# A recurrence's step matrices from half angles, partly summed on TensorE, with 48 pairs of steps

**Profiler page.** How to read it: one execution, slowest core, us unless ns; L and a number is a source line. 1 busy time by engine, 2 the same in 40 slices (tenths; PEclk the granted TensorE clock), 3 DMA queues, 4 the chain that set the end, 5 groups by cost and what they waited for, 6 DMA issues and landing times.

```text
span 493.2 us, 7998 instructions
## 1 busy us (share of the span) xinstructions
PE 358.6 (73%) x2351; PEld 300.6 (61%) x2351; DVE 291.6 (59%) x1417; ACT 157.3 (32%) x322; POOL 232.2 (47%) x256
## 2 busy tenths in 40 slices
PE   4798100229561899999839979235999999999992
PEld 4553100114551688888627769224999999999991
DVE  3879999999987255544457248993343344334320
ACT  1189803241165111111124213462323323332320
POOL 4304387899303577777320001234455655555433
PEclk9699555558765699999958999855999999999997
DMA  8239000000040122222179950094223333233222
GB/s 242 43 96 221 1 0 1 1 8 25 0 136 17 54 78 76 82 73 80 49 234 298 295 143 1 1 162 128 37 51 49 54 52 52 44 57 48 39 25 24
DMA packets 37900, 37.95 MB, mean 77 GB/s; under 512 B 7530, under 2 KB 34014, under 8 KB 37858
## 3 DMA queue, kind: packets, MB, share of 16 engines
q1 hardware_dynamic: 26342, 21.91, 17.8%
q0 software_dynamic: 9312, 14.03, 14.0%
q10 hardware_dynamic: 2204, 1.49, 1.1%
HBM read 27.06 MB, written 10.37 MB: 76 GB/s over the span
## 4 chain that ended last, share of the span: by engine, by line
PE 39%; DMA 22%; DVE 19%; POOL 8%; issue 7%; ACT 3%; POOLq 1%; SPq 0%; DVEq 0%; ACTq 0%
DMA out<-reg,idxs 16%; PE bank L1717 11%; PE bank L1676 7%; PE bank L1691 3%; DVE bank L1094 2%; DVE reg L1087 2%; PE bank L1852 2%; PE bank L1703 2%; PE bank L1695 2%; DMA xn_rows<-gate 2%; DMA con<-in_consts 2%; PE bank L1758 2%; PE bank L1662 1%; DVE st L992 1%; PE bank L1887 1%
## 5 line engine op out<-in xcount | busy, mean ns | idle before, releaser
L1717 PE MATMUL bank<-reg 128*128 (+1 forms) x558 | 105.7, 335 | 1.5 <-DVE reg L1353 0.7
L1717 PEld LDWEIGHTS bank<-reg 128*128 128x128 f32 (+1 forms) x558 | 90.0, 191 | 11.9 <-issue 8.0
L668 POOL DMA_INDIRECT out<-reg,idxs x31 | 49.4, 1593 | 62.5 <-DMA out<-reg,idxs 35.4
L652 POOL DMA_INDIRECT reg<-xn_rows,idxs x62 | 60.6, 978 | 31.5 <-issue 19.6
L1364 DVE TENSOR_SCALAR reg<-bank,gs 128x192 f32<-128x192 f32 x31 | 12.9, 418 | 87.8 <-PE bank L1717 87.8
L1691 PE MATMUL bank<-xTs,xT 128*128 128x128 f32 x372 | 48.0, 280 | 0.0
L863 ACT ACTIVATE reg<-bank 128x384 f32<-128x384 f32 x31 | 15.2, 491 | 100.4 <-PE bank L1695 100.4
L1691 PEld LDWEIGHTS bank<-xTs,xT 128*128 128x128 f32 x372 | 45.2, 196 | 0.4 <-DVE xTs L1339 0.4
L1094 DVE TENSOR_REDUCE bank<-reg 128x6 f32<-128x24 f32 x320 | 44.3, 184 | 0.1
L1087 DVE TENSOR_TENSOR reg<-reg,bank 128x24 f32<-128x24 f32 x320 | 43.0, 175 | 0.8 <-ACT reg L821 0.6
L661 POOL DMA_INDIRECT expert_rows<-reg,idx x31 | 30.6, 987 | 19.2 <-DVE reg L1362 11.6
(11 more groups left out here) (289 smaller groups left out, 714.6 us busy)
## 6 DMA issues: line engine op xcount, KB each, us to landing
reg<-in_w2b SPq DMA_DIRECT2D x8, 576.0 KB, 9.1
reg<-in_w1b SPq DMA_DIRECT2D x8, 384.0 KB, 9.3
reg<-in_w1a SPq DMA_DIRECT2D x8, 216.0 KB
reg<-in_w2a SPq DMA_DIRECT2D x8, 216.0 KB
xn_rows<-xn SPq DMA_DIRECT2D x4, 384.0 KB, 3.3
reg<-in_w1b SPq DMA_DIRECT2D x16, 96.0 KB, 8.2
xn_rows<-xn SPq DMA_DIRECT2D x1, 1152.0 KB, 8.3
out<-h SPq DMA_DIRECT2D x1, 1152.0 KB, 10.2
```

The costliest lines, as they stand in the source:

```text
L652: pool.indirect_dma_start(xs[:, i % RING, 0:(D, D2)[l]], None, xd[l], bass.IndirectOffsetOnAxis(ap=idxs[:, i:i + 1], axis=0)).then_inc(xs_ ...
L668: pool.indirect_dma_start(out, bass.IndirectOffsetOnAxis(ap=idxs[:, i:i + 1], axis=0), ys[:, i % RING, :], None, compute_op=ALU.add).then_ ...
L1717: ins = MM(bank[6][:, 0:D], (hTs if l == 0 else hT2[:, p])[0:r, c * P:(c + 1) * P], w2v[0:r, bass.ds(e * (nhc * D) + c * D, D)], start=(c ...
```

**Starting point.**

- Time, median of 3 runs (lowest to highest): 495.11 us (493.58 to 496.16)
- Time of the profiled execution: 495.02 us
- Its span in the profile: 493.2 us
- PE busy: 358.6 us (73%)
- DVE busy: 291.6 us (59%)
- POOL busy: 232.2 us (47%)
- ACT busy: 157.3 us (32%)
- Mean granted TensorE clock: 0.839 of full speed

**Computes.**

```python
def _rodrigues(b, v):
    theta = jnp.linalg.norm(b, axis=-1, keepdims=True)
    k = b / jnp.maximum(theta, 1e-08)
    c = jnp.cos(theta)
    s = jnp.sin(theta)
    cross = jnp.cross(k, v)
    dot = jnp.sum(k * v, axis=-1, keepdims=True)
    return v * c + cross * s + k * dot * (1.0 - c)
...
def step(h, xs):
    b_t, d_t, u_t = xs
    h_new = d_t[:, None, None] * _rodrigues(b_t, h) + u_t
    return (h_new, h_new)
```

**Patch.** The entries of the step matrices are written with the half angle: scalar `q0 = cos(theta/2)` and vector `v = b sin(theta/2) / theta`, both times the root of twice the decay. A diagonal entry is then `q0^2 + v_r^2 - d`, an off-diagonal one `v_r v_q` minus or plus `q0 v_s`. For the first chunk VectorE makes the off-diagonal entries and GpSimd the diagonal. For chunks 1 and 2 GpSimd makes the products, ScalarE the squares, TensorE adds them up in PSUM (products with the identity and its negative, `assemble`), and ScalarE copies the sums into `Mt`. The angles of chunks 1 and 2 are made one after the other with a second set of buffers. Pairs go from 32 to 48, so the scan has 96 single and 48 pair steps in place of 128 and 32, and the filled-in states are 33 on GpSimd, in two parts, and 15 on VectorE. The projections use banks 0 and 1 beside banks 2 to 7. The diff, cut to its core (`angle` and `matrix` helpers of before are gone; the new set of buffers and the helpers that only changed names are left out):

```diff
-PBLK = (8, 8, 8, 8)
+PBLK = (8,) * 6
...
+        UB = [2, 3, 4, 5, 6, 7, 0, 1, 4, 5, 6, 7]
+        RECIP_AT = (30, 38)
...
@@ GpSimd @@
-            for c in range(1, NCHUNK):
-                prep_angle(pool, nc.gpsimd, link, c)
-                prep_matrix(pool, nc.gpsimd, link, c)
+            G = nc.gpsimd
+            pool.wait_ge(cs_ready, 1)
+            pool.wait_ge(rd_ready, 1)
+            link(G.tensor_tensor(setA.cs[:, 0], setA.cs[:, 0], setA.rd[:, 0], ALU.mult))
+            G.tensor_tensor(setA.th[:, 0], setA.cs[:, 0], chunk(dec, 0), ALU.subtract)
+            pool.wait_ge(w2_ready, 1)
+            link(G.tensor_tensor(setB.trig, setA.v, setA.sq, ALU.mult))
+            G.tensor_tensor(entries(0, slice(0, 11, 5)), setB.trig, setA.th[:, 0:1].to_broadcast(b3),
+                            ALU.add).then_inc(diag_ready, 1)
+            def angle_left(c):
+                S = sets[c]
+                pool.wait_ge(turns_ready, c)
+                link(G.tensor_tensor(S.nn[:, 0], S.nn[:, 0], S.th[:, 1], ALU.add))
+                G.tensor_tensor(S.yy[:, 0], S.nn[:, 0], S.nn[:, 1], ALU.add).then_inc(y_ready, 1)
+            def quaternion(c):
+                S = sets[c]
+                pool.wait_ge(trig_ready, c + 1)
+                pool.wait_ge(rd_ready, c + 1)
+                G.tensor_tensor(S.fq[:, 1], S.trig[:, 2], S.rd[:, 0], ALU.mult).then_inc(q0_ready, 1)
+                link(G.tensor_tensor(S.fq[:, 0], S.trig[:, 0], S.rd[:, 0], ALU.mult))
+                pool.wait_ge(rk_ready, c + 1)
+                link(G.tensor_tensor(S.fq[:, 0], S.fq[:, 0], S.rk[:, 0], ALU.mult))
+                G.tensor_tensor(S.v, chunk(biv, c), S.fq[:, 0:1].to_broadcast(b3), ALU.mult).then_inc(v_ready, 1)
+                pool.wait_ge(v_ready, c)
+                G.tensor_tensor(S.vv[:, 0:2], S.v[:, 0:2], S.v[:, 1:3], ALU.mult)
+                G.tensor_tensor(S.vv[:, 2], S.v[:, 2], S.v[:, 0], ALU.mult).then_inc(vv_ready, 1)
+                pool.wait_ge(q0_ready, c)
+                G.tensor_tensor(S.qk, S.v, S.fq[:, 1:2].to_broadcast(b3), ALU.mult).then_inc(qk_ready, 1)
+            theta2(G, pool, link, 1)
+            theta2(G, pool, link, 2)
+            angle_left(1)
+            quaternion(1)
+            angle_left(2)
+            quaternion(2)
...
+                pool.wait_ge(m_ready, (i0 + 2 * n - 1) // TCH + 1)
+                if b == 0:
+                    pool.wait_ge(ev_act, 12)
...
@@ ScalarE @@
+            act.wait_ge(ev_dve, 3)
             squares_of(act, 0)
+            proj_evac(0, [0])
+            theta_of(act, 0)
+            nc.scalar.activation(scr[:, :], con[:, C_EPS:C_EPS + 1], ACT.Sin)
+            xt_evac(4)
+            trig_of(act, link, 0)
+            act.wait_ge(trig_ready, 1)
+            nc.scalar.activation(setA.cs[:, 0], setA.trig[:, 2], ACT.Square).then_inc(cs_ready, 1)
             proj_evac(0, [3])
+            act.wait_ge(ev_act, 2)
+            nc.scalar.activation(setA.rd[:, 0], chunk(dec, 0), ACT.Copy, scale=2.0).then_inc(rd_ready, 1)
             xt_evac(5)
+            proj_evac(0, [1, 2])
             proj_evac(1)
+            bivectors(2)
+            act.wait_ge(m_ready, 1)
+            act.wait_ge(ev_act, 8)
+            act.wait_ge(ev_biv, 3)
+            squares_of(act, 1)
+            squares_of(act, 2)
+            proj_evac(2, [3, 0])
+            act.wait_ge(ev_act, 9)
+            theta_of(act, 1)
+            theta_of(act, 2)
+            act.wait_ge(zero_done, 16 * 4)
+            turns_of(act, link, 1)
+            trig_of(act, link, 1)
+            proj_evac(2, [1, 2])
+            nc.scalar.activation(negI, ident, ACT.Copy, scale=-1.0).then_inc(neg_ready, 1)
...
+            def keep_diagonal(c):
+                act.wait_ge(asm_mm, 4 * (c - 1) + 1)
+                nc.scalar.activation(entries(c, slice(0, 6, 5)),
+                                     bank[4][:, :].rearrange("p (e a t) -> p e a t", e=2, a=NCH), ACT.Copy)
+                nc.scalar.activation(entries(c, slice(10, 11)),
+                                     bank[7][:, 0:U].rearrange("p (e a t) -> p e a t", e=1, a=NCH),
+                                     ACT.Copy).then_inc(diag_ev, 1)
+            def keep_off(c):
+                for r, (bk, sl) in enumerate(((5, slice(1, 5, 3)), (6, slice(6, 10, 3)), (4, slice(2, 9, 6)))):
+                    act.wait_ge(asm_mm, 4 * (c - 1) + 2 + r)
+                    ins = nc.scalar.activation(entries(c, sl),
+                                               bank[bk][:, :].rearrange("p (e a t) -> p e a t", e=2, a=NCH), ACT.Copy)
+                ins.then_inc(m_ready, 1)
...
-            for c in range(1, NCHUNK):
-                squares_of(act, c)
-                theta_of(act, link, c)
-                trig_of(act, link, c)
-                keep_states(c - 1)
+            turns_of(act, link, 2)
+            keep_states(0)
+            squares_q0(1)
+            squares_v(1)
+            keep_diagonal(1)
+            keep_off(1)
+            trig_of(act, link, 2)
+            keep_states(1)
+            squares_q0(2)
+            squares_v(2)
+            keep_diagonal(2)
+            keep_off(2)
+            keep_pairs(0)
+            keep_pairs(1)
             keep_states(2)
             xt_evac(NPAIR)
             xt_evac(NPAIR + 1)
             ln_std(2, 0)
             ln_norm(2, 0, h)
-            keep_pairs(0)
+            keep_pairs(2)
+            keep_pairs(3)
             keep_states(3)
-            for b in range(1, len(PBLK)):
-                keep_pairs(b)
+            keep_pairs(4)
+            keep_pairs(5)
             keep_states(4)
...
@@ VectorE @@
-            prep_angle(dve, V, link, 0)
+            S = setA
+            theta2(V, dve, link, 0)
+            dve.wait_ge(th_ready, 1)
+            link(V.tensor_scalar(S.yy[:, 0], S.th[:, 1], float(1.0 / np.pi), MAGIC, ALU.mult, ALU.add))
+            link(V.tensor_scalar(S.yy[:, 0], S.yy[:, 0], MAGIC, None, ALU.subtract))
+            link(V.scalar_tensor_tensor(out=S.nn[:, 0], in0=S.yy[:, 0], scalar=-C1, in1=S.th[:, 1],
+                                        op0=ALU.mult, op1=ALU.add))
+            V.scalar_tensor_tensor(out=S.yy[:, 0], in0=S.yy[:, 0], scalar=-C2, in1=S.nn[:, 0],
+                                   op0=ALU.mult, op1=ALU.add).then_inc(y_ready, 1)
             recip_of(dve, V, link, 0)
-            dve.wait_ge(ev_act, 3)
-            prep_matrix(dve, V, link, 0)
-            dve.wait_ge(ev_act, 8)
+            dve.wait_ge(rk_ready, 1)
+            dve.wait_ge(trig_ready, 1)
+            link(V.tensor_tensor(S.fq[:, 0], S.trig[:, 0], S.rk[:, 0], ALU.mult))
+            link(V.tensor_tensor(S.v, chunk(biv, 0), S.fq[:, 0:1].to_broadcast(b3), ALU.mult))
+            dve.wait_ge(rd_ready, 1)
+            V.tensor_tensor(S.sq, S.v, S.rd[:, 0:1].to_broadcast(b3), ALU.mult).then_inc(w2_ready, 1)
+            dve.wait_ge(w2_ready, 1)
+            V.tensor_tensor(S.qk, S.sq, S.trig[:, 2:3].to_broadcast(b3), ALU.mult)
+            V.tensor_tensor(S.vv[:, 0:2], S.v[:, 0:2], S.sq[:, 1:3], ALU.mult)
+            link(V.tensor_tensor(S.vv[:, 2], S.v[:, 2], S.sq[:, 0], ALU.mult))
+            for r, (minus, plus) in enumerate(((1, 4), (6, 9), (8, 2))):
+                s = (r + 2) % 3
+                V.tensor_tensor(entries(0, minus), S.vv[:, r], S.qk[:, s], ALU.subtract)
+                ins = V.tensor_tensor(entries(0, plus), S.vv[:, r], S.qk[:, s], ALU.add)
+            link(ins)
+            dve.wait_ge(diag_ready, 1)
+            dve.sem_inc(m_ready, 1)
+            dve.wait_ge(ev_act, 4)
             for b in range(2):
-                ins = V.memset(ring[b], 1.0)
-            ins.then_inc(ring_ready, 1)
+                V.memset(ring[b][:, :, :, 3:4], 1.0)
+            V.memset(slot(0)[:, :, 0:3], 0.0).then_inc(ring_ready, 1)
...
+            steps(0, RECIP_AT[0])
+            recip_of(dve, V, link, 1)
+            steps(RECIP_AT[0], RECIP_AT[1] - RECIP_AT[0])
+            recip_of(dve, V, link, 2)
+            steps(RECIP_AT[1], TCH - RECIP_AT[1])
+            dve.wait_ge(m_ready, 2)
+            dve.wait_ge(ev_act, 12)
+            steps(TCH, PAIR0 - TCH)
+            for q in range(2):
+                dve.wait_ge(back_mm, q + 1)
+                hv = h[:, q:q + 3:2, :].rearrange("p a (n c) -> p a c n", c=3)
+                last = V.tensor_tensor(hv, hv, bank[q][:, 0:384].rearrange("p (c a n) -> p a c n", c=3, a=2),
+                                       ALU.add)
+            link(last)
+            dve.sem_inc(h_added, 1)
+            ln_start(2, 0, h)
+            pair_steps(0)
+            ln_end(2, 0)
+            for b in range(1, len(PBLK)):
+                pair_steps(b)
...
@@ TensorE @@
+            def assemble(c):
+                S = sets[c]
+                def pair_of(bk, n=2):
+                    return bank[bk][:, 0:n * U].rearrange("p (e a t) -> p e a t", e=n, a=NCH)
+                if c == 1:
+                    pe.wait_ge(neg_ready, 1)
```

(221 more changed lines are left out.)

33 lines of the change are left out of this document (1 added, 32 removed).

**Predicted.** VectorE's nearly gapless recurrence, with the chain of waits from its end, was taken to bound the kernel. 495.1 - 6.9 (steps) - 4.0 (earlier start) + 5.4 (waits) = 489.6 us, 8 times in 10 between 484 and 495.

**After the run.** New time over old: 1.0057, so slower.

The kernel after takes 496.61 us (median of 31 executions, 495.25 to 500.91), the kernel before in the same series 494.18 us (490.84 to 496.57): the ratio is 1.0057, 95% interval 1.004 to 1.0073. It is slower by a little over half a per cent, where 489.6 us was forecast.

The account below looks back on a forecast made before the run.

Parts of the forecast that it names:

- keeps up only just over six: GpSimd's supply of pair products to the scan: 3.7 us a block against VectorE's 3.5 us, barely enough over six blocks.
- 16 fewer steps: VectorE's scan: 160 steps become 144 (96 single, 48 pairs) at 0.43 us each, 6.9 us less.
- The scan starts earlier: Ahead of the scan: one eviction less, sine table loaded earlier, fewer VectorE operations; estimated gain 4 us.
- Waits for supply: In the scan: chunk 1 2 to 3 us late, chunk 2 about 3 us, pair products barely keeping up; 5.4 us charged.
- An assembly at 12.3 us: TensorE's sums for one chunk, 5,376 columns: 12.3 us warm, from three 384-column products in 2.64 us, or 19.5 us before.
- The slower way that was named: TensorE cold in both assemblies: each 7.2 us later, scan waits for both, 504 us; chance of ending slower 0.12.

**Why the prediction was wrong.**

**The main cause.** An operation on 4 elements a partition, which ends a normalization between the first and the second pair block, stood 8.92 us, and the scan behind it. GpSimd ran 36 pair products without a break at that time, from 100.88 to 115.75 us, and the operation ended at 115.77 us. Beside runs of the kernel before, which took 493.9 to 495.2 us, the kernel with the stall took 496.6 us (1.0057 of it). With the operation's second input in PSUM it took 0.16 us and the kernel 491.4 us (0.9915); with GpSimd held still for it 0.16 us and 489.4 us (0.9891); with a short break after every third product 0.38 us and 489.2 us (0.9892). So without this stall the change is about 1% faster, by 0.9892 (0.9854 to 0.9929) with the breaks.

**The step that failed.** The forecast took GpSimd's pair products only as a supply that might come late: 3.7 us a block where VectorE uses one up in 3.5 us, so that GpSimd "keeps up only just over six", within 5.4 us charged for all waits. The products did come in time (with GpSimd held up by 2.51 us the scan still ended at 124.97 us, in place of 133.39). What the sum put at nothing is what the run of products does to VectorE's own operations with two inputs in SBUF, and that cost 8.5 us (8.92 in place of 0.42). The change put one such operation into the run: before, the normalization ended at 107.39 us, ahead of the pair products, in 0.42 us; after, the pairs begin at step 96, so it ends among them.

The Trainium skill, "SBUF — State Buffer", section "SBUF: two separate sides", says that VectorE and GpSimd share a port pair as an exclusive lock, which a VectorE operation with two SBUF inputs needs against a GpSimd operation that reads SBUF, and that whoever starts first holds it for the whole instruction. The inputs' part agrees with the trace: two in SBUF 8.92 us, one in PSUM 0.16 us, and a reciprocal with one input 0.18 us just ahead of it. Were the wait only for the instruction under way, it would be at most one product, 0.45 us; the trace shows 21 further products pass first, and that decides. Why the operation does not get in where one product ends and the next begins is not shown.

**The other terms**, each against its rows:

- 16 fewer steps, 6.9 us: right. A step is still 0.43 us and the scan has 288 sums in place of 320.
- The scan starts earlier, 4 us forecast: 1.84 us measured (51.88 to 50.04 us). VectorE took up the sines' results at 36.92 us, 2.2 us earlier than 39.08, but then waited 1.32 us for ScalarE, and two operations took 2.03 and 2.10 us while GpSimd ran its part from 39.72 to 46.79 us; those that followed it, of the same size, took 0.6 us. That GpSimd is the reason here too is read from the rows and was not tried by itself.
- Waits for supply, 5.4 us forecast (2 to 3 us for chunk 1, about 3 us for chunk 2): none for chunk 1, which was ready at 80.10 us and wanted near 82.6 us, and 1.79 us ahead of the first pair block, which needs chunk 2 (before 0.65 us). A wait of 1.75 us for the normalization's standard deviation, which ScalarE makes, was not forecast.
- An assembly at 12.3 us, by 2.64 us for three products: the first took 11.5 us, which is luck. Its first 3.5 us ran at a granted clock of 0.50, and the 2.64 us had been read where the granted clock was 0.80 in the mean (114.3 to 117.2 us); at 1.00, 1,024 columns took 1.72 us (75.43 to 77.15 us), which would make 9.0 us for the 5,376.
- The slower way that was named, TensorE at the cold rate through both assemblies, did not come: in the first the granted clock was 0.50 only up to 71 us and 1.00 from 72.4 to 79 us, and in the second it was 1.00 from 89.5 to 97 us. The kernel ended slower by a way that was not named.

The account closes: -1.84 (start) - 6.9 (steps) + 1.1 (first pair block's wait) + 1.75 (standard deviation) + 8.5 (the stall, 8.92 - 0.42) + 1.0 (two scalings ahead of the reciprocals, 0.58 and 0.96 us in place of 0.28 each) = +3.6 us, and the scan ends 3.85 us later. That 489.2 us lies so near the forecast of 489.6 us, once the stall is gone, is partly luck: 2.2 us too much gain at the start and 2.5 us too much wait (5.4 against 1.1 + 1.75) cancel.

**What to carry to other kernels.**

Before moving work onto GpSimd, or a small VectorE operation into a stretch where GpSimd runs instructions back to back, look at where the VectorE operation's inputs lie: with two in SBUF, as here, it can cost the rest of GpSimd's run, however small the operation is. An input in PSUM (0.16 us), a break in GpSimd's run (0.38 us), or the place that the operation had before, ahead of the products (0.42 us), took the stall away here. In a profile, look for a tiny operation with a long time whose end coincides with the end of the other engine's run; no view of waits lists it.

**What was not expected of the hardware.**

- The scan's own products, with one input in PSUM, kept 0.43 us a step all through GpSimd's runs.
- The stall depends on where in the run the operation comes. In the kernel before, with the end of the normalization moved 8 steps later, it came 2.2 us into the run of pair products and got in after 0.28 us. Moved to the last place ahead of the pairs, it came 5.7 us into a run of the same products and stood 9.21 us, to the end, and that kernel took 504.45 us in place of 493.93 us (1.0216, 1.0177 to 1.0255). In the profiled execution of the kernel after with twelve more products behind the 36, it got in ahead of the end, after nine of the twelve.
- How long GpSimd has run without a break does not decide it alone. In the kernel before as it stands, the operation came 5.1 us into an unbroken run of other GpSimd operations that read SBUF, and got in after 0.42 us (107.39 to 107.81 us), where one of them ended. These are longer, 0.73 us each in place of 0.45:

```profile
102.27 2.10 POOL L416 TENSOR_TENSOR reg<-reg 128x256 f32<-128x256 f32 x3
...
107.06 0.73 POOL L457 TENSOR_TENSOR reg<-reg 128x256 f32<-128x256 f32 x1
107.74 0.73 POOL L458 TENSOR_TENSOR reg<-reg 128x256 f32<-128x256 f32 x1
```

What opens the way in the one case and closes it in the other stays open: the cases are few, and the starts of the pair products lie 0.41 us apart both where the operation got in and where it did not.
